# Layer 2's factor row through DRAM, and a new order of the second head, layer 2 and the node transposes

**Trace summary.** The page is one execution under the profiler, slowest core; times in us unless marked ns, Lnnn a source line. Parts: engine busy times, 40 slices in busy tenths (PEclk is TensorE's granted clock), DMA queues, the critical chain, the costliest instruction groups (busy, mean ns, idle before and its releaser), DMA issues.

```text
span 837.6 us, 16780 instructions
## 1 busy us (share of the span) xinstructions
PE 814.3 (97%) x6119; PEld 772.8 (92%) x6119; DVE 658.2 (79%) x1769; ACT 577.7 (69%) x1226; POOL 363.2 (43%) x373
## 2 busy tenths in 40 slices
PE   8988979999999999999999999999999999999997
PEld 8888969999999999999999999999999999999986
DVE  5757778796978879697887979788797978869664
ACT  3646757676877767787676778767677876765744
POOL 1632534445354444535444454544535454442420
PEclk9999989999999999999999999999999999999999
DMA  6111120311311131131113113121311302011001
GB/s 233 52 52 63 52 64 2 101 51 52 101 51 57 47 101 51 53 101 51 53 51 101 51 52 101 36 68 51 102 52 52 101 26 78 26 42 36 2 26 50
DMA packets 43920, 52.19 MB, mean 62 GB/s; under 512 B 10288, under 2 KB 27584, under 8 KB 43840
## 3 DMA queue, kind: packets, MB, share of 16 engines
q1 hardware_dynamic: 43840, 51.13, 19.0%
HBM read 42.61 MB, written 8.52 MB: 61 GB/s over the span
## 4 chain that ended last, share of the span: by engine, by line
PE 94%; DVE 3%; ACT 1%; issue 1%; DMA 0%; POOL 0%; DVEq 0%; ACTq 0%
PE sums L1226 41%; PE proj L1192 28%; PE sums L1265 12%; PE turn L1178 3%; PE turn L1243 3%; PE rows L1209 2%; PE turn L1312 2%; PE rows L1201 1%; DVE prob L888 1%; PE sums L1280 1%; DVE prob L932 0%; DMA x_in<-in_x 0%; DVE prob L942 0%; DVE halves L816 0%; POOL rstd L406 0%
## 5 line engine op out<-in xcount | busy, mean ns | idle before, releaser
L1226 PE MATMUL sums<-y,prob 128*128 128x129 f32 x2048 | 246.8, 278 | 2.0 <-issue 1.5
L1226 PEld LDWEIGHTS sums<-y,prob 128*128 128x128 f32 x2048 | 240.3, 195 | 3.9 <-issue 2.1
L888 DVE SCALAR_TENSOR_TENSOR prob<-rows,r,mask 128x512 f32<-128x512 f32 x320 | 222.8, 743 | 8.8 <-PE rows L1209 8.8
L1192 PE MATMUL proj<-w,hT 128*128 128x264 f32 (+2 forms) x1152 | 153.1, 290 | 0.6 <-DVE w L760 0.6
L486 ACT COPY xl<-proj 128x258 f32<-128x258 f32 (+2 forms) x256 | 96.2, 376 | 78.3 <-PE proj L1192 76.6
L1192 PEld LDWEIGHTS proj<-w,hT 128*128 128x128 f32 x1152 | 144.8, 190 | 2.5 <-issue 0.6
L425 POOL TENSOR_TENSOR hT<-whole,hT 128x512 fp32r<-128x512 f32 x60 | 77.4, 1301 | 135.8 <-ACT hT L501 135.8
L425 POOL TENSOR_TENSOR h2T<-whole,h2T 128x512 fp32r<-128x512 f32 x64 | 89.6, 1400 | 95.2 <-ACT h2T L501 95.2
L1226 PE MATMUL sums<-xl,prob 128*128 128x257 f32 x512 | 115.3, 382 | 0.0
L1265 PE MATMUL sums<-xl,prob 128*128 128x256 f32 x480 | 110.5, 378 | 0.0
L1226 PEld LDWEIGHTS sums<-xl,prob 128*128 128x128 f32 x512 | 95.6, 189 | 16.1 <-DVE z L904 2.3
(11 more groups left out here) (109 smaller groups left out, 1070.4 us busy)
## 6 DMA issues: line engine op xcount, KB each, us to landing
adj_in<-in_adj SPq DMA_DIRECT2D x16, 1024.0 KB, 5.1
reach_row<-reach_dram SPq DMA_DIRECT2D x60, 256.0 KB, 3.7
x_in<-in_x SPq DMA_DIRECT2D x16, 512.0 KB, 3.8
out_x<-o SPq DMA_DIRECT2D x15, 512.0 KB, 3.0
prob<-in_L_gnn_W SPq DMA_DIRECT2D x1, 512.0 KB, 4.7
xl<-in_L_gnn_W SPq DMA_DIRECT2D x1, 512.0 KB, 7.5
out_x<-prob SPq DMA_DIRECT2D x2, 256.0 KB, 2.1
xl<-in_L_gnn_W SPq DMA_DIRECT2D x1, 256.0 KB, 7.7
```

Of the source, the lines that this page charges most:

```text
L888: nc.vector.scalar_tensor_tensor(out=into[:, c, :], in0=rows_b[k][:], scalar=sc.r[:, c, i:i + 1], in1=mask[b.slot][:, c, :], op0=ALU.max, ...
L1192: last = nc.tensor.matmul(proj_b[b][:, 0:n], parts[a][:, k, c * P:(c + 1) * P], w[v][k], start=(k == 0 and a == 0 and v == 0), stop=(k == ...
L1226: last = nc.tensor.matmul(sums_b[k][:, j * n:(j + 1) * n], weight[:, c, d * P:(d + 1) * P], y(c), start=(c == 0), stop=(c == NC - 1))
```

**Timings so far.**

| | before |
|---|---|
| time, median of 3 runs | 841.82 us (838.27 to 841.95) |
| the profiled execution | 839.38 us, span 837.6 us |
| TensorE (PE) busy | 814.3 us, 97% |
| VectorE (DVE) busy | 658.2 us, 79% |
| ScalarE (ACT) busy | 577.7 us, 69% |
| GpSimd (POOL) busy | 363.2 us, 43% |
| chain that ended last, PE's share | 94% |
| mean granted TensorE clock | 0.989 |

**Reference program.**

```python
def gat_layer(x, mask, W, a_src, a_dst, bias, concat):
    xl = (x @ W).reshape(B, N, H, F)
    asrc = jnp.einsum('bnhf,hf->bnh', xl, a_src)
    adst = jnp.einsum('bnhf,hf->bnh', xl, a_dst)
    e = jax.nn.leaky_relu(asrc[:, :, None, :] + adst[:, None, :, :], 0.2)
    e = jnp.where(mask[..., None], e, NEG_INF)
    attn = jax.nn.softmax(e, axis=1)
    out = jnp.einsum('bsdh,bshf->bdhf', attn, xl)
    ...

h = relu(layernorm(x))
h = elu(gat_layer(h, mask, W1, ..., concat=True))     # layer 1, four heads
x = x + gat_layer(h, mask, W2, ..., concat=False)     # layer 2, one head
h = relu(layernorm(x))
Wh = h @ W                                            # layer 3
e = leaky_relu((Wh @ a1)[:, :, None] + (Wh @ a2)[:, None, :], 0.2)
attention = jax.nn.softmax(where(adj > 0, e, -9e15), axis=1)
x = x + leaky_relu(attention @ Wh, 0.2)
```

**Patch.** Where a step has both a graph at the front and a late one (13 of the steps, t = 3 to 15), layer 2's factor row is stored to DRAM, loaded spread, and made by ScalarE in place of TensorE. VectorE makes all the second head's weights before layer 2's, and waits for layer 3's second bank ahead of both; `q1_1` and `q2` change places among the row banks. ScalarE normalises the next graph's nodes between the copies of layer 2's projection, and TensorE transposes them between head 0's sums and layer 2's.

```diff
--- before.py
+++ after.py
@@ -125,6 +125,8 @@
 
 def by_act(s, name):
 
+    if name == "q2":
+        return bool(s.front and s.late)
     return name in [f"q1_{h}" for h in range(HEADS) if s.t >= FROM_DRAM_SINCE[h]]
 
 
@@ -135,8 +137,8 @@
     if s.t < FROM_DRAM_SINCE[0]:
         return uses(("peak3", 1), ("peak1", 1), ("q1_0", 1), ("row3", 1), ("peak2", 1), ("q2", 1),
                     ("q1_1", 1), ("q1_2", 1), ("q1_3", 1))(s)
-    return uses(("peak3", 1), ("peak1", 1), ("row3", 1), ("peak2", 1), ("q1_0", 1), ("q2", 1),
-                ("q1_1", 1), ("q1_2", 1), ("q1_3", 1))(s)
+    return uses(("peak3", 1), ("peak1", 1), ("row3", 1), ("peak2", 1), ("q1_0", 1), ("q1_1", 1), ("q2", 1),
+                ("q1_2", 1), ("q1_3", 1))(s)
 
 
 ROWS = Ring(rows_order)
@@ -230,6 +232,7 @@
         row3 = sb("row3", [P, NODES])
         reach_row = sb("reach_row", [P, HEADS, NODES])
         reach_dram = nc.dram_tensor("reach_dram", (HEADS, P, NC), F32).ap()
+        reach2_dram = nc.dram_tensor("reach2_dram", (P, NC), F32).ap()
         low_col = sb("low_col", [P, NC])
         z3 = sb("z3", [P, NC])
         rz3 = sb("rz3", [P, NC])
@@ -292,6 +295,8 @@
         rows_full, rows_free = sem("rows_full"), sem("rows_free")
         rows_written = sem("rows_written")
         reach_stored = sem("reach_stored")
+        reach2_stored = sem("reach2_stored")
+        row2_landed = sem("row2_landed")
         row_landed = [sem(f"row_landed{h}") for h in range(HEADS)]
         prob_full = [sem(f"prob_full{i}") for i in range(3)]
         peak_made = [sem(f"peak_made{i}") for i in range(3)]
@@ -317,6 +322,10 @@
 
             return 16 * max(s.front.n - FROM_DRAM_SINCE[h], 0)
 
+        def rows2_before(s):
+
+            return max(min(s.t, BATCHES) - FROM_DRAM_SINCE[0], 0)
+
         def by_node(row):
 
             return row.rearrange("p (n c) -> p c n", c=NC)
@@ -362,6 +371,7 @@
                     sp.wait_ge(reach_made[0], n + 1)
                     for h in range(HEADS):
                         sp.wait_ge(row_landed[h], landings(s, h))
+                    sp.wait_ge(row2_landed, rows2_before(s) * 16)
                     sp.dma_start(reach_dram.rearrange("h p c -> p h c"), sc1.reach_by_head[:]).then_inc(reach_stored, 16)
                     sp.wait_ge(reach_stored, n * 16 + 16)
                     sp.wait_ge(rows_written, ROWS_ACT.before(s))
@@ -369,6 +379,16 @@
                         if by_act(s, f"q1_{h}"):
                             sp.dma_start(reach_row[:, h, :], spread(reach_dram[h:h + 1].rearrange("h p c -> h (p c)"))
                                          ).then_inc(row_landed[h], 16)
+                if s.back and by_act(s, "q2"):
+                    n = rows2_before(s)
+                    sp.wait_ge(reach_made[1], s.back.n + 1)
+                    sp.wait_ge(row2_landed, n * 16)
+                    sp.dma_start(reach2_dram, sc2.reach_by_head[:, 0, :]).then_inc(reach2_stored, 16)
+                    sp.wait_ge(reach2_stored, n * 16 + 16)
+                    sp.wait_ge(row_landed[0], n * 16 + 16)
+                    sp.wait_ge(rows_written, ROWS_ACT.use(s, "q1_0")[0] + 1)
+                    sp.dma_start(reach_row[:, 0, :], spread(reach2_dram.rearrange("(o p) c -> o (p c)", o=1))
+                                 ).then_inc(row2_landed, 16)
                 if s.late:
                     sp.wait_ge(out_made, s.late.n * 2 + 2)
                     sp.dma_start(out_v[s.late.n], o[:]).then_inc(out_stored, 16)
@@ -572,6 +592,27 @@
                 nc.scalar.activation(by_chunk(rows_b[k][:]), by_node(reach_row[:, h, :]), ACT.Exp, scale=-FALL
                                      ).then_inc(rows_written, 1)
 
+            def spread_exp2(s):
+
+                use, k = ROWS.use(s, "q2")
+                act.wait_ge(rows_free, use - 1)
+                act.wait_ge(row2_landed, rows2_before(s) * 16 + 16)
+                nc.scalar.activation(by_chunk(rows_b[k][:]), by_node(reach_row[:, 0, :]), ACT.Exp, scale=-FALL
+                                     ).then_inc(rows_written, 1)
+
+            def scale2(s):
+
+                act.wait_ge(r_made[1], s.back.n + 1)
+                for c in range(NC):
+                    nc.scalar.activation(xl2[:, c, 0:DIM], xl2[:, c, 0:DIM], ACT.Copy,
+                                         scale=xl2[:, c, DIM:DIM + 1]).then_inc(y2_made, 1)
+
+            def normalise_one(s, c):
+
+                act.wait_ge(shift_made[0], s.after.n + 1)
+                nc.scalar.activation(norm1.out[:, c, :], x_in[s.after.slot][:, c, :], ACT.Identity,
+                                     scale=norm1.rstd[:, c:c + 1], bias=norm1.shift[:, c:c + 1])
+
             def low_row(s):
 
                 use, k = ROWS.use(s, "row3")
@@ -622,19 +663,27 @@
                     from_proj(s, "proj2", 0, xl2[:, 0, :])
                 if s.tail:
                     low_row(s)
+                if s.late and s.after:
+                    normalise_one(s, 0)
                 if s.back:
                     from_proj(s, "proj2", 1, xl2[:, 1, :])
                 if s.tail and not s.last:
                     exps3(s, 0)
+                if s.late and s.after:
+                    normalise_one(s, 1)
                 if s.back:
                     from_proj(s, "proj2", 2, xl2[:, 2, :])
                 if s.tail and not s.last:
                     exps3(s, 1)
+                if s.late and s.after:
+                    normalise_one(s, 2)
                 if s.back:
                     from_proj(s, "proj2", 3, xl2[:, 3, :])
                 if s.tail and not s.last:
                     exps3(s, 2)
                     exps3(s, 3)
+                if s.late and s.after:
+                    normalise(s.after, 0, norm1, x_in[s.after.slot], range(3, 4))
                 if s.front and by_act(s, "q1_0"):
                     spread_exp(s, 0)
                 if s.t == 0:
@@ -657,17 +706,19 @@
                     score_exps(s.back, 1, sc2, xl2[:, :, DIM:DIM + 1])
                 if s.late:
                     leaky_out(s.late, 0)
+                if s.front and s.late:
+                    spread_exp(s, 1)
                 if s.front and s.back:
                     mask_turned(s, 0)
                     mask_turned(s, 1)
+                if s.front and s.back and not s.late:
                     spread_exp(s, 1)
                 if s.late and s.t != BATCHES:
                     leaky_out(s.late, 1)
                 if s.back:
-                    act.wait_ge(r_made[1], s.back.n + 1)
-                    for c in range(NC):
-                        nc.scalar.activation(xl2[:, c, 0:DIM], xl2[:, c, 0:DIM], ACT.Copy,
-                                             scale=xl2[:, c, DIM:DIM + 1]).then_inc(y2_made, 1)
+                    scale2(s)
+                if s.back and by_act(s, "q2"):
+                    spread_exp2(s)
                 if s.front:
                     spread_exp(s, 2)
                 if s.t == BATCHES:
@@ -675,7 +726,7 @@
                 if s.tail and not s.last:
                     for c in range(NC):
                         scale3(s, c)
-                if s.after and s.t != 0:
+                if s.after and s.t != 0 and not s.late:
                     normalise(s.after, 0, norm1, x_in[s.after.slot], range(NC) if s.front else range(NC // 2, NC))
                 if s.front:
                     elu_exp(0, SUMS.use(s, "head0", 1)[0])
@@ -865,6 +916,7 @@
             def scores2(s):
 
                 top(s, "2", sc2)
+                dve.wait_ge(reach2_stored, rows2_before(s) * 16)
                 nc.vector.tensor_scalar(sc2.rel[:], xl2[:, :, DIM:DIM + 1], sc2.top[:], None, ALU.subtract)
                 nc.vector.tensor_scalar(sc2.reach, xl2[:, :, DIM + 1:DIM + 2], sc2.top[:], 0.0, ALU.add, ALU.max
                                         ).then_inc(reach_made[1], 1)
@@ -1017,13 +1069,18 @@
                     weights3(s, 3)
                 if s.front and by_act(s, "q1_0"):
                     head_weights(s, 0)
-                if s.back:
+                if s.back and not by_act(s, "q2"):
                     weights(s, s.back, "q2", 0, 1, sc2, prob2)
-                if s.front and s.back:
+                if s.front and s.back and not s.late:
                     head_weights(s, 1, range(0, 1))
                 if s.late:
                     dve.wait_ge(sums_free, SUMS.use(s, "sum3", 1, s.late)[0] + 1)
-                if s.front and s.back:
+                if s.front and s.late:
+                    head_weights(s, 1)
+                    head_out(0, 0, SUMS.use(s, "head0", 0))
+                    weights(s, s.back, "q2", 0, 1, sc2, prob2)
+                    head_out(0, 1, SUMS.use(s, "head0", 1))
+                elif s.front and s.back:
                     head_out(0, 0, SUMS.use(s, "head0", 0))
                     head_weights(s, 1, range(1, 2))
                     head_out(0, 1, SUMS.use(s, "head0", 1))
@@ -1363,6 +1420,8 @@
```

(4 more changed lines are left out.)

**Predicted.** TensorE, busy 97% of the span, was taken to bound the kernel. A 2.3 us stall less 0.43 saved gave 1.9 us a step, 24 in 13 steps, or 866; a little off for slack made 864 us, range 848 to 874.

**Effect.** Slower: a run takes 2.2% more time than it did.

The changed kernel took 858.1 us (median of 4 runs, 857.22 to 858.68) against 840.71 us for the kernel before (median of 4, 838.27 to 841.95). The ratio is 1.0221, with a 95% interval of 1.0201 to 1.0241: the change costs 2.2%. The forecast was 864 us.

A forecast was written before the change was run, and what follows sets the result against it.

The forecast's parts named there:

- TensorE bounds this stretch: From layer 3's sums into the first head's and layer 2's, TensorE runs without a gap; busy 97% of the span.
- taking four transposes off TensorE saves 0.43 us a step: The four transposes spreading layer 2's factor leave TensorE: 0.43 us in each of 13 steps, 5.6 us in all.
- VectorE idles 1.7 us for the bank: VectorE, ready at 415.2, waits for layer 3's second bank, which ScalarE frees at 416.9: 1.7 us idle.
- the second head's four products and one output stand between head 0's and layer 2's: On VectorE, products at 0.67 us each and an output of about 0.8 precede layer 2's four, which end at 423.1.
- TensorE stalls 2.3 us and the net loss is 1.9: Layer 2's second block of sums needs a bank freed near 423.9, against 421.6; net of 0.43, 1.9 us a step.
- slack that may open: A little taken off the 866 us total, down to the predicted 864, for slack elsewhere.
- the row by DRAM is in time: Layer 2's factor row, with two more transfers before it, should be there when VectorE needs it.
- the moved normalisations fill gaps: The four node normalisations, 2.06 us, put ahead of ScalarE's freeing of the bank, mostly fill its gaps; that time is left.
- The other side: Bank free before VectorE asks, products ahead of TensorE: only the removal counts, 836 us; faster was given 0.07.

**Why the prediction was right, and which term was too large.**

The main cause: layer 2's products come after TensorE has come for them. VectorE sat idle 1.22 us in each of 13 steps for a bank of layer 3's sums, and then did the second head's four products and a head output before layer 2's. TensorE's stretch from the start of head 0's sums to the start of head 1's grew from 11.64 to 13.49 us. With the wait alone put behind the second head's products the kernel took 848.4 us; with layer 2's row written sooner as well, 842.3, against 838.7 for the kernel before on that chip and 857.3 for the changed one, worked out from its ratio of 1.0221. So of a loss of 18.6 us, taking the early wait away gives back 9, and the row, which is late once that wait is gone, 6. The 3.6 left go by the trace to the order of VectorE's work, in which layer 2's products still end after TensorE needs them; that order was not undone by itself.

Step by step, for a forecast of 864 us against 858.1 measured:

- That TensorE bounds this stretch, so a late operand costs in full: right. A step grew by 1.42 us from layer 2's sums to the next step's (49.10 to 50.52), which is what the stretch grew by, 1.85, less the 0.43 of the transposes.
- That taking four transposes off TensorE saves 0.43 us a step: right as a term, but it bought nothing. With the transposes put between the halves of head 0's sums and all else changed, the stretch took 13.49 us as without them, for TensorE's wait before layer 2's sums fell from 1.07 to 0.63 us.
- That VectorE idles 1.7 us for the bank: this term was mis-sized, it was 1.22. The forecast took the time at which the bank comes free, 416.9, from the old order of ScalarE. There ScalarE itself had waited 0.38 us for a row bank ahead of the copy that frees it. With the row banks in their new order the second head's row no longer needs the bank of the first head's, it is written ahead of the mask copies, and that wait is gone: from the first copy of layer 3's sums to the end of the second it took 422.06 - 417.64 = 4.42 us, where it had taken 416.91 - 411.99 = 4.92, and 0.38 of these 0.50 are the wait.
- That the second head's four products and one output stand between head 0's and layer 2's, at 0.67 us a product and about 0.8 for the output: right, the output took 425.48 - 424.75 = 0.73. From the first product of head 0 to the last of layer 2 the forecast has 10.6 us and the trace 428.20 - 418.15 = 10.05, and the difference is nearly all the 0.5 us of the term before.
- That TensorE stalls 2.3 us and the net loss is 1.9: the stretch grew by 1.85, net 1.42, and most of the difference is the same 0.5. The stall itself was 1.07 + 1.03 = 2.10 us, ahead of layer 2's sums and within them; 0.25 of it did not show as growth, since the stretch is that much shorter with the node transposes in it (11.39 us against 11.64 when they alone were moved). The few microseconds taken off "for slack that may open" pointed the right way, with no row behind them.
- That the row by DRAM is in time: right in the changed kernel, by 0.8 us. With the early wait gone it was late by 0.44 us, for ScalarE wrote it after four scalings.
- That the moved normalisations fill gaps: right. The node work moved alone gave a ratio of 0.999 (0.9976 to 1.0004).
- The other side, 836 us if the products come ahead of TensorE: no run with this order of products got there. The best, with the wait later and the row sooner, took 842.3 us, still 0.3% over the kernel before, because layer 2's products and head 0's second output keep VectorE until 424.67 + 0.61 = 425.28 in that run's step, and TensorE, which began layer 2's sums at 422.91, could ask for the bank of the second of its four blocks 1.74 us later, at 424.65 (with the node work moved alone, where nothing is waited for, the four blocks took 6.95 us).

The wait cost so much by its place in the program. It is needed only before head 0's first output, which adds to the same count of freed banks, and four products that do not depend on it stood behind it. The Trainium skill says of this, in PSUM — Partial Sum Buffer, Engine vs sequencer instructions, that the queues of ScalarE, VectorE and GpSimd are strict FIFO. The traces agree: VectorE sat idle from 420.88 to 422.10 though the second head's row was written by 418.13 + 1.12 = 419.25, and moved down by four instructions the wait showed no idle time at all.

**What to carry to other kernels.**

When an engine's order is changed, write down for each consumer the time at which its operand is ready and the time at which it arrives, in that step; here VectorE needed 426.22 - 420.88 = 5.3 us from the end of head 0's products to the end of layer 2's first, and 7.3 us to the end of its last, and TensorE came for the first after 425.25 - 420.81 = 4.4 us; busy shares (96% and 77%) said nothing of it. Put a wait directly before the instruction that needs it, and when one wait is taken away, look for the next: here a row written behind unrelated work was 0.44 us late as soon as the first was gone. Time removed from the bounding engine ahead of a point where it waits for another is not won.

**What the runs showed of the hardware.**

In the changed kernel the store of layer 2's 2 KB of factors was issued at 416.54 and landed 1.8 us later, the load that waits for it was issued at 418.36, and it landed 3.5 us after that, with 256 KB written. This small round trip is thus 5.3 us. All 73 spread loads of the kernel had a median of 3.8 us from issue to landing. The Trainium skill gives in SBUF — State Buffer, The DMA setup-cost knee, a fixed cost of about 2 us for each transfer whatever its size. The 13 stores took 1.4 to 2.4 us from issue to landing, 1.4 in the median. So the trace agrees only roughly: the range holds 2 us, and most stores were quicker.

```profile
416.54 0.32 SPq L386 DMA_DIRECT2D reach_dram<-reach  x1
418.36 0.32 SPq L390 DMA_DIRECT2D reach_row<-reach_dram  x1
```

What I had not expected is the 0.25 us by which the stretch grew shorter when the node transposes were put between head 0's sums and layer 2's and nothing else was changed (11.39 against 11.64 us). In the kernel before, TensorE's weight loads waited 0.17 us there for a bank of head 0's sums. With the transposes in between they wait for nothing at that place. The row of the kernel before:

```profile
419.32 6.81 PEld L1226 LDWEIGHTS sums<-xl,prob 128*128 128x128 f32 x32 [0.17 <-DVE z L904]
```

The gain would be 12 x 0.25 = 3.0 us in all, as the last of the 13 steps has no node transposes; the timed runs, with an interval from -2.0 to +0.3 us, do not show that much. Where the other 0.08 us of a step come from stays open.
